# Stages between the first expert block and the last expert layers, issued in small interleaved steps

### What does this kernel compute?

```python
def _mlstm_head(q, k, v, ig, fg, eps=1e-06):           # attention of layer 2 ("att2"), 4 heads of 32
    log_f = jax.nn.log_sigmoid(fg)
    cs = concatenate([0, cumsum(log_f)])
    log_d = where(tri, (cs - cs.T)[1:, 1:] + ig.T, neg)
    m = max(log_d, axis=-1)
    d = exp(log_d - m)
    c = q @ (k.T / sqrt(dh)) * d
    n = maximum(sum(c, axis=-1), exp(-m))
    return c / (n + eps) @ v                            # then an RMS norm of each head
def _L2_ffn_ref(...):                                   # "ffn2": 8 experts of 256, top 2 of a softmax
    y = einsum('tei,ehi->teh', silu(h1) * h3, w2); out = einsum('te,teh->th', expert_w, y)
def _L3_xattn_ref(...):                                 # "att3": 16 heads of 8
    sim = einsum('bhnd,bhsd->bhns', xpos(q), xpos(k)) * decay_mask
    ret = groupnorm(einsum('bhns,bhsd->bhnd', sim, v))
    return ret * silu(query @ g_w.T + g_b) @ out_w.T + out_b
def _L3_ffn_ref(...):                                   # "moe0" to "moe3": four layers of 4 experts of 512
x = x + tanh(g_xattn[2]) * _L2_xattn_ref(layernorm(x), ctx, ctx)
x = x + tanh(g_ffn[2]) * _L2_ffn_ref(layernorm(x), ...)
x = x + tanh(g_xattn[3]) * _L3_xattn_ref(layernorm(x), ctx, ctx, ...)
x = x + tanh(g_ffn[3]) * _L3_ffn_ref(layernorm(x), ...)
```

### What does the change do?

The list of steps is written out anew from the second half of ffn1 on, with far smaller steps: one expert chunk (u), one expert's output (y), one stage of a norm (n, m, rn), one pair of score tiles (sc), one group of four heads (off, diag, ret), and so on. att2 of half 0 begins between the expert chunks of ffn1, and its later steps alternate with the early ones of att2 of half 1; the rest of half 1 stands between the chunks of ffn2 of half 0. att3 of half 0 stands between the chunks of ffn2 of half 1; att3 of half 1 follows it in front of moe0, with the norm and projection of half 0 between its groups, and its own norm and projection between the chunks of moe0. The rings of PSUM banks are cut anew, and a bank's next user waits for whoever had the bank before, of any ring. In att2 the gates of the two sequences are put on eight partitions of 256 elements, where they stood on four of 512, and the mask is added by bfloat16 matmuls into the bank; ScalarE then takes the exponential straight from the bank with a bias for each row, where VectorE added the column term and the mask into SBUF first. The bodies of the other steps keep their instructions.

```diff
-SEGMENTS = [("att0", 0), ("att0", 1), ("ffn0", 0), ("ffn0", 1), ("att1", 0), ("ffn1", 0), ("att1", 1),
-            ("ffn1", 1), ("att2", 0), ("att2", 1), ("ffn2", 0), ("ffn2", 1), ("att3", 0), ("att3", 1)]
-SEGMENTS += [(f"moe{l}", hf) for l in range(L3) for hf in range(2)]
-
-def steps_of(segments):
...
-    special = {
...
-        ("att2", 1): [("body1", "att2", 1), ("body2", "att2", 1), ("tail", "att2", 0), ("head", "ffn2", 0)],
-        ("ffn2", 0): [("body1", "ffn2", 0), ("body2", "ffn2", 0), ("tail", "att2", 1), ("head", "ffn2", 1)],
-        ("att3", 1): [("body1", "att3", 1), ("body2", "att3", 1), ("head", "moe0", 0)],
-        ("moe0", 0): [("body1", "moe0", 0), ("tail", "att3", 1), ("body2", "moe0", 0), ("head", "moe0", 1)],
...
+def ffn_steps(name, hf, beside):
+    C = CHUNKS[name]
+    out = []
+    for k in range(EXPERTS[name] * C):
+        e = k // C
+        out += [(f"u{k}", name, hf)]
+        if e and k % C == C - 1:
+            out += [(f"y{e - 1}", name, hf)]
+        out += beside.get(k, [])
+    return out + [(f"y{EXPERTS[name] - 1}", name, hf), ("last", name, hf)]
+def of(name, hf, words):
+    return [(w, name, hf) for w in words.split()]
+def moe_steps(name, hf, after=None, beside={}):
+    out = []
+    for k in range(L3 * F0):
+        e, c = divmod(k, F0)
+        out += [(f"h{e}{c}", name, hf)]
+        if (e, c) == (0, 3):
+            out += of(name, hf, "ct")
+        if (e, c) == (1, 1):
+            out += of(name, hf, "bias xe2")
+        if (e, c) == (1, 3):
+            out += of(name, hf, "xe3 y0") + (of(*after, "head") if after else [])
+        if (e, c) == (2, 0) and after and after[0] != "moe0":
+            out += of(*after, "lg")
+        if (e, c) == (2, 3):
+            out += (of(*after, "wt") if after and after[0] != "moe0" else []) + of(name, hf, "y1")
+        if (e, c) == (3, 3):
+            out += of(name, hf, "y2")
+        out += beside.get(k, [])
+    return out + of(name, hf, "y3 last")
+EXPERTS = {"ffn1": 7, "ffn2": 8}
+CHUNKS = {"ffn1": 1, "ffn2": 2}
+def steps_of():
+    out = [("head", "att0", 0), ("body1", "att0", 0), ("body2", "att0", 0), ("tail", "att0", 0), ("body2", "att0", 1),
+           ("head", "ffn0", 0), ("body1", "ffn0", 0), ("tail", "att0", 1), ("head", "ffn0", 1), ("body2", "ffn0", 0),
+           ("body1", "ffn0", 1), ("tail", "ffn0", 0), ("scores", "att1", 0), ("body2", "ffn0", 1),
+           ("body1", "att1", 0), ("body2", "att1", 0), ("tail", "att1", 0), ("hx", "ffn1", 0), ("hl", "ffn1", 0),
+           ("tail", "ffn0", 1)]
+    out += ffn_steps("ffn1", 0, {3: of("att1", 1, "scores")})
+    out += [("body2", "att1", 1), ("tail", "att1", 1), ("hx", "ffn1", 1), ("hl", "ffn1", 1)]
+    return out + middle() + layers()
+def quad(k, hf):
+    out = of("att3", hf, f"off{k} diag{2 * k} diag{2 * k + 1}")
+    if k:
+        out += of("att3", hf, f"ret{k - 1}")
+    if k and k % 2 == 0:
+        out += of("att3", hf, f"tok{k // 2 - 1}")
+def middle():
+    a1, b1 = (lambda w: of("ffn1", 0, w)), (lambda w: of("ffn1", 1, w))
+    a2, b2 = (lambda w: of("att2", 0, w)), (lambda w: of("att2", 1, w))
+    a3, b3 = (lambda w: of("att3", 0, w)), (lambda w: of("att3", 1, w))
+    fa, fb = (lambda w: of("ffn2", 0, w)), (lambda w: of("ffn2", 1, w))
+    out = ffn_steps("ffn1", 1, {0: a1("n0"), 1: a1("n1"), 2: a1("n2"), 3: a1("n3") + a2("hx"), 4: a2("hg flog g0 g1"),
+                                5: a2("g2 g3"), 6: a2("g4 g5")})
+    out += a2("em cols rows0 rows1 sc0g0") + b1("n0 n1") + a2("sc1g0") + b1("n2") + a2("rows2 val0g0") + b1("n3")
+    out += a2("rows3 val1g0") + b2("hx") + a2("sc0g1 out0 mv0") + b2("hg flog g0 g1") + a2("sc1g1") + b2("g2 g3")
+    out += a2("val0g1 val1g1") + b2("g4 g5") + a2("out1 mv1 m0") + b2("em cols rows0 rows1")
+    out += a2("m1 m2 m3 m4 m5 n0 n1") + b2("rows2 rows3 sc0g0") + a2("n2 n3") + b2("sc1g0") + fa("hx hl")
+    out += ffn_steps("ffn2", 0, {
+        0: fa("t0"), 1: b2("val0g0") + fa("t1"), 2: b2("val1g0") + fa("t2"), 3: b2("sc0g1"), 4: b2("sc1g1"),
+        5: b2("out0 mv0 val0g1"), 6: b2("val1g1") + a3("k"), 8: b2("out1 mv1 m0"), 9: b2("m1 m2") + a3("v"),
+        10: b2("m3 m4"), 11: b2("m5 n0"), 12: b2("n1 n2"), 13: b2("n3"), 14: fb("hx"), 15: fb("hl t0")})
+    out += ffn_steps("ffn2", 1, {
+        0: fb("t1") + fa("n0 n1"), 1: fb("t2") + fa("n2"), 2: fa("n3"), 3: a3("hx"), 4: a3("hq"), 5: a3("hg gate"),
+        9: quad(0, 0) + quad(1, 0), 10: quad(2, 0), 11: quad(3, 0), 12: quad(4, 0) + quad(5, 0), 13: quad(6, 0),
+        14: quad(7, 0), 15: a3("ret7 tok3")})
+    out += a3("rn0 rn1") + fb("n0 n1 n2") + a3("rn2 rn3") + fb("n3") + a3("rn4 rn5") + b3("hx k hq v")
+    out += b3("hg gate") + a3("rn6 rn7 px") + quad(0, 1) + a3("pl p0") + quad(1, 1) + a3("p1 p2") + quad(2, 1)
+    out += a3("p3 p4") + quad(3, 1) + a3("p5 p6") + quad(4, 1) + a3("p7 p8") + quad(5, 1) + a3("p9") + quad(6, 1)
+    return out + quad(7, 1) + b3("ret7 tok3") + of("moe0", 0, "head")
+def layers():
+    b3 = lambda w: of("att3", 1, w)
+    beside = {0: b3("rn0 rn1"), 2: b3("rn2 rn3"), 4: b3("rn4 rn5"), 5: b3("rn6 rn7"), 7: b3("px"), 8: b3("pl p0"),
+              10: b3("p1 p2 p3 p4"), 12: b3("p5 p6 p7 p8"), 14: b3("p9")}
+    out = moe_steps("moe0", 0, None, beside) + of("moe0", 1, "head") + of("moe0", 0, "tail")
+    segments = [(f"moe{l}", hf) for l in range(L3) for hf in range(2)] + [None]
+    for k in range(1, 2 * L3):
+        if k > 1:
+            out += of(*segments[k - 1], "tail")
+        out += moe_steps(*segments[k], segments[k + 1])
+    return out
...
+        if (part, name, hf) == ("hx", "ffn1", 1):
+            rings.update({"a": [0, 1, 5], "d": [2, 3, 4], "s": [7], "o": [6]})
...
+        if (part, name, hf) == ("head", "moe0", 1):
+
+            rings.update({"a": [0, 1, 4, 5], "d": [2, 3], "o": [6, 7]})
...
+                if name == "att2" and part[:4] == "rows":
+                    h = int(part[4])
+                    act.wait_ge(dve_drained, at["d", "cols"].drained)
+                    for st in range(2):
+                        turn = at["a", "rows", h, st]
+                        act.wait_ge(act_filled, turn.filled)
+                        w = S - P * st
+                        for b in range(NB):
+                            last = act.activation(decay[h][:, b, 0:S] if st == 0 else decay[h][:, b, S:S + P],
+                                                  BANK[turn.bank][:, w * b:w * (b + 1)], ACT.Exp,
+                                                  bias=a_tok[hf][:, st, MH * b + h:MH * b + h + 1])
+                        last.then_inc(act_drained, 1)
...
+                    two = [bank(at["a", "rows", h, st]) for st in range(2)]
+                    mm(two[0][:, :], sel[:, h, :], negrun[hf][:, :, :], start=True)
+                    mm(two[1][:, 0:2 * P], sel[:, h, :], negrun[hf][:, :, P:S], start=True)
+                    for st in range(2):
+                        w = S - P * st
+                        for b in range(NB):
+
+                            last = mm(two[st][:, w * b:w * b + P], ident16, mask16, start=False, stop=True)
+                        last.then_inc(act_filled, 1)
...
-                    for bs in batches:
-                        last = dve.tensor_tensor_scan(row[0][:, bs], row[3][:, bs], row[3][:, bs], 0.0, ALU.add, ALU.bypass)
+                    last = dve.tensor_tensor_scan(row[0], row[3], row[3], 0.0, ALU.add, ALU.bypass)
...
-                    def exponents(h):
-
-                        turn = at["d", "rows", h]
-                        b_ = take(turn)
-                        d_ = decay[h]
-                        for b in range(NB):
-                            t0 = 2 * b
-                            dve.scalar_tensor_tensor(d_[:, b, 0:S], b_[:, b * S:(b + 1) * S], a_tok[hf][:, t0, h:h + 1],
-                                                     addmask, ALU.add, ALU.min)
-                            last = dve.scalar_tensor_tensor(d_[:, b, S:S + P], b_[:, b * S + P:(b + 1) * S],
-                                                            a_tok[hf][:, t0 + 1, h:h + 1], addmask[:, 0:P], ALU.add, ALU.min)
-                        drained(last, turn)
-                        dve.engine_nop().then_inc(dexp_in, 1)
```

More of the change, by code:

```diff
@@ L251, in plan @@
-        if kind == ("att3", "tail") and hf == 1:
-            use("a", "yt"), use("d", "proj")
+            C = CHUNKS[name]
+            if part == "hx":
+                use("a", "xt")
+            if part == "hl":
+                use("d", "logits")
+            if part[0] == "u":
+                use("a", "gate", *divmod(int(part[1:]), C)), use("d", "up", *divmod(int(part[1:]), C))
+            if part[0] == "y":
+                use("o", "y", int(part[1:]))
+        if name == "att2":
+            if part == "hx":
+                use("a", "xt")
+            if part == "hg":
+                use("d", "gates")
+            if part == "cols":
+                use("d", "cols")
+            if part[:4] == "rows":
```

(218 more changed lines are left out.)

717 lines of the change are left out of this document (249 added, 468 removed), and 8 rows, old and new, of the table special.

### Where does the old version spend its time?

One profiled execution on the slowest core, in us unless ns is written; L12 is line 12 of the kernel. 1 busy time (PEld: TensorE's weight loads), 2 busy tenths in 40 slices (PEclk: granted clock), 3 DMA queues, 4 the chain that ended last, 5 costly groups with the idle time before them and its releaser, 6 DMA issues.

```text
span 822.9 us, 12118 instructions
## 1 busy us (share of the span) xinstructions
PE 719.6 (87%) x4740; PEld 493.5 (60%) x4740; DVE 455.8 (55%) x1391; ACT 284.2 (35%) x510; POOL 65.9 (8%) x85
## 2 busy tenths in 40 slices
PE   5679898998676868679999988889999999999997
PEld 2667676566334443435665655556667866867776
DVE  5557686267695473655677565566543353353432
ACT  1347675431221432213221222226333343343432
POOL 4200010040420000011000000000000000000000
PEclk9659999999677965557999975559999999999999
DMA  4710030500000003000001102000002001100000
GB/s 135 163 50 2 1 145 3 205 1 0 0 1 0 1 0 154 0 1 1 0 1 34 44 2 76 1 1 2 1 2 98 5 1 45 59 1 1 1 14 14
DMA packets 11863, 26.01 MB, mean 32 GB/s; under 512 B 800, under 2 KB 10272, under 8 KB 10784
## 3 DMA queue, kind: packets, MB, share of 16 engines
q1 hardware_dynamic: 11664, 25.12, 9.5%
q10 hardware_dynamic: 144, 0.13, 0.1%
HBM read 18.32 MB, written 0.52 MB: 23 GB/s over the span
## 4 chain that ended last, share of the span: by engine, by line
PE 56%; DVE 11%; ACT 2%; POOL 2%; issue 2%; DVEq 0%; ACTq 0%
PE bank L844 56%; POOL W_scratch L634 1%; POOL RS L588 1%; DVE arena L1791 1%; DVE X L1410 0%; DVE hidden L1774 0%; ACT XT L670 0%; DVE st L1604 0%; DVE W_scratch L1914 0%; DVE W_scratch L1339 0%; DVE W_scratch L1887 0%; DVE W_scratch L1884 0%; DVE W_scratch L1342 0%; DVE arena L1914 0%; DVE W_scratch L1842 0%
## 5 line engine op out<-in xcount | busy, mean ns | idle before, releaser
L670 ACT ACTIVATE hidden<-bank,small 128x512 f32<-128x512 f32 x154 | 104.9, 687 | 150.6 <-PE bank L844 150.6
L844 PEld LDWEIGHTS bank<-arena,hidden 128*128 128x128 f32 x1024 | 118.5, 192 | 12.0 <-issue 12.0
L844 PE MATMUL bank<-arena 128*128 128x512 f32 x256 | 122.7, 614 | 0.1
L844 PE MATMUL bank<-arena,hidden 128*128 128x128 f32 x1024 | 118.4, 275 | 0.0
L844 PE MATMUL bank<-XT,W_scratch 128*128 128x512 f32 x200 | 104.1, 664 | 1.0 <-DVE W_scratch L1896 0.7
L1980 DVE SCALAR_TENSOR_TENSOR W_scratch<-bank,comb,W_scratch 128x128 f32<-128x128 f32 x128 | 36.1, 344 | 105.5 <-PE bank L844 105.4
L844 PEld LDWEIGHTS bank<-W_scratch,hidden 128*128 128x128 f32 x560 | 69.5, 197 | 23.2 <-issue 22.9
L588 POOL TENSOR_TENSOR RS<-VE,mhalf 128x4 f32<-128x4 f32 (+1 forms) x24 | 28.0, 1165 | 677.8 <-DVE VE L1609 334.9
L670 ACT ACTIVATE gated<-bank 128x512 f32<-128x512 f32 x62 | 36.5, 596 | 118.7 <-PE bank L844 117.8
L844 PE MATMUL bank<-W_scratch,hidden 128*128 128x128 f32 x560 | 70.1, 281 | 7.6 <-DVE hidden L1774 7.5
L844 PEld LDWEIGHTS bank<-arena 128*128 128x128 f32 x256 | 45.9, 194 | 43.4 <-issue 42.1
(11 more groups left out here) (231 smaller groups left out, 969.6 us busy)
## 6 DMA issues: line engine op xcount, KB each, us to landing
arena<-w_dram SPq DMA_DIRECT2D x4, 2048.0 KB, 7.8
W_scratch<-w_dram SPq DMA_DIRECT2D x1, 3072.0 KB, 10.4
q<-hidden SPq DMA_DIRECT2D x12, 128.0 KB
W_scratch<-w_dram SPq DMA_DIRECT2D x1, 1536.0 KB, 6.7
k<-W_scratch SPq DMA_DIRECT2D x12, 128.0 KB
q<-W_scratch SPq DMA_DIRECT2D x12, 128.0 KB
W_scratch<-w_dram SPq DMA_DIRECT2D x1, 1344.0 KB, 9.6
small<-small_dram SPq DMA_DIRECT2D x1, 1312.5 KB, 14.9
```

The lines of the kernel that those rows point to most:

```text
L670: act.activation(dst, src, func, **kw).then_inc(act_drained, 1)
L844: return pe.matmul(dst, lhsT, rhs, start=start, stop=stop, is_transpose=turn or None, skip_group_check=True)
```

### What were the times without the change?

| | |
|---|---|
| median of three runs | 826.95 us (821.49 to 828.42) |
| the profiled execution: own time, span | 824.47 us, 822.9 us |
| TensorE matmul busy | 719.6 us, 87% of the span |
| VectorE busy | 455.8 us, 55% |
| ScalarE busy | 284.2 us, 35% |
| mean granted TensorE clock | 0.862 of full speed |
| chain of waits that ended last | TensorE 56%, VectorE 11%, ScalarE 2%, GpSimd 2% |

### What was predicted before the run?

It took no engine to be full where the change acts, the attentions running at a low clock, and TensorE nearly full in ffn2. Terms -21 + 22 - 34 - 3 = -36 gave 791 us, range 766 to 820.

### Did it help?

New time over old: 1.0056, so slower.

The changed kernel takes 829.27 us (median of 20 runs, 823.69 to 831.37), the kernel before 824.2 us (median of 20). The ratio is 1.0056, with a 95% interval of 1.0038 to 1.0074: no gain, and a loss of some 0.6%, where some 4% of gain was forecast.

A forecast was written before the change was run, and what follows sets the result against it.

The forecast's parts named there:

- attention 2 less 21: Attention 2: its two halves overlap and mask and column terms leave VectorE, so 68 us becomes about 47, minus 21.
- ffn2 plus 22: Ffn2: takes in the rest of attention 2 and attention 3's first half; TensorE gains some 22 us, 104 becomes 126.
- attention 3 behind ffn2 less 34: Attention 3 behind ffn2: only its second half remains exposed, at a low clock; 81 us becomes 47, minus 34.
- edges less 3: At the edges, not located further: some 3 us more come off.
- The rival of the prediction: In-order queues: attention waits hold expert chunks; ffn2 grows 50 us, attentions return 15 and 23, about 839 us; slower by over 1%: 0.08.
- The reading of VectorE's spare time: In ffn2: VectorE has 36 us to spare, and attention 3's masked copies, 0.684 us each, fit under the matmuls.

### Why was the prediction wrong?

The forecast was 791 us, 36 us less than before, out of four terms: attention 2 less 21, ffn2 plus 22, attention 3 behind ffn2 less 34, edges less 3. Measured is a ratio of 1.0056. In the traces the terms are -12.8, +29.6, -16.1 and near nothing, so the first three were off to the bad side by 8, 8 and 18 us.

**The main cause.** The change moves work out of stretches that were not paced by that work into one that was. In ffn2 TensorE is full (in the kernel before it had matmuls in 96.7 of 99.7 us), so what is moved in is paid there in full; behind ffn2 only that part of the moved time is saved which had covered no wait. With half 0's groups of attention 3 (the matmuls of four heads each) put back behind ffn2 alone, ffn2's second half got 21 us shorter and attention 3 some 16 us longer, and the kernel took 825.82 us (ratio 1.0032, 1.0008 to 1.0056). With attention 2's later matmuls of half 1 put back in front of ffn2 alone, the two stretches moved by +11.5 and -12.0 us, and the kernel took 826.91 us (ratio 1.0045). Neither is told apart from the changed kernel: both moves came out even. On top of that come two costs, each shown by a run: a longer matmul path in attention 2, which the change brought (7.8 us), and the low clock of the groups left behind ffn2 (8 us), which the kernel before had too. With both taken out the kernel took 806.06 us, a ratio of 0.9827 (0.9758 to 0.9896) where the forecast came to 0.957, so much of the forecast gain is missing even then.

**Attention 3 behind ffn2, put at 34 us less, gave 16.1 (75.7 to 59.6 us).** This is the step that failed by most, and it failed twice. First, half 0's groups used to fill TensorE while half 1 went through layer norm, projection, rotation and the transfers that stack its q and k; with them gone the lead-in, from the end of ffn2 to half 1's first group, stands bare, 28.4 us with 8.94 us of matmuls. The prediction said that this half "remains exposed", but gave the lead-in no duration of its own. Half 1 made to read half 0's stacked q and k, and so without its own rotation and transfers, had a lead-in of 16.4 us, and that kernel took 820.11 us. Second, the groups themselves ran at 0.51 of the clock and took 31.2 us. With 17 matmuls whose result nobody reads put into the lead-in's gaps, the same groups ran at 1.00 in 20.2 us, the whole stretch took 48.2 us, and the kernel 819.7 us. The prediction named the low clock of this stretch, but the 47 us it put there are reached, nearly, only with the groups at the full one.

**Attention 2, put at 21 us less, gave 12.8 (74.2 to 61.4 us).** The prediction took the column term and the mask off VectorE as a gain, 13 us in all, and passed over in half a sentence that "TensorE and ScalarE take them over". The stretch was paced by TensorE, at a clock of 0.58: there a head's row products and mask cost 3.5 us, and in half 1 0.87 us more of waiting for ScalarE to empty a bank. With the work back on VectorE, and the new order of the steps kept, the stretch took 55.7 us and the kernel 819.48 us, ratio 0.9961 (0.9939 to 0.9983). Relieving an engine that does not pace a stretch, at the cost of the one that does, lengthened it.

**Ffn2, put at plus 22 us, took plus 29.6.** The mechanism was right and the term too small: TensorE's busy time rose by 24.2 us (half 0's groups of attention 3, put at 16 us there, cost 17.4), and 5.4 us of waits came with it, among them four of 0.81 us for ScalarE's copies ahead of the turnings of the outputs. The rival of the prediction, that steps in order hold the expert chunks up by some 28 us more than the work moved in, did not come: the waits are 5.4 us.

**The reading of VectorE's spare time** (36 us of 104 in ffn2) was true, and beside the point: the vector work did fit, but the matmuls that came with it did not.

What stays open: the profiled execution of the changed kernel is 5 us shorter than its median, so no trace shows all of the 0.6% by which it is slower. In attention 2 of half 1 only 2 us came back with the work on VectorE; the trace shows a wait of 6.98 us for VectorE behind half 0's head norm in its place, and no run took that away.

### What carries over to other kernels?

Before moving work from an idle stretch into a full one, write down what the idle stretch will wait for once the work is gone: only the part of the moved time that exceeds this wait is saved, and all of it is paid where TensorE is full. Price every stretch at the clock that its own row shows, and ask what the change does to the idle time ahead of it. Shift an operation between engines towards the one that waits in that stretch, by the waits and not by the totals.

### What did the runs show of the hardware?

In attention 3 the granted clock followed what TensorE did just before, for the same work. Behind a lead-in with three gaps of 7.17, 8.61 and 3.71 us the twelve bfloat16 score matmuls of a step ran in 1.46 us at a clock of 0.51, the lower of the two levels; with the gaps filled by matmuls whose result nobody reads, down to 2.01, 1.75 and 1.44 us, they ran in 0.84 us at 1.00, the upper one. The Trainium skill, "TensorE: Matmul & The Clock Gate", says in its Part 1 on the clock gate that the slow state is the default and that activity lifts the engine out of it. The two traces agree, 31.2 against 20.2 us for the same groups.

A high busy share went with a low clock in attention 2 of the changed kernel: it had matmuls in 49.91 of 61.43 us and was granted 0.58 on the mean. Most of them were products over 8 or 32 rows; whether that is why, no run here asked.

Two gains of about 8 us each, one in attention 2 and one in attention 3, added up to a ratio of 0.9827, so the clock's low spells did not simply move elsewhere, as I had thought possible.
